# Second attention of a two-layer transformer kernel: scores issued a head earlier, exponentials placed before an eviction, a projection placed a step later

### What is the reference?

```python
# x: (8, 256, 256) after adaptive layernorm; q1, k1, q2, k2: 8 wide per head, v: 16 wide
A1 = causal_sdpa(q1, k1, v)
A2 = causal_sdpa(q2, k2, v)
diff = A1 - lam * A2
diff = diff / sqrt(mean(diff * diff, -1) + EPS)
out = ((1 - LAMBDA_INIT) * diff).transpose(0, 2, 1, 3).reshape(8, 256, 256) @ Wproj
```

### What does the change do?

- PE: `score(b, i + 1)` comes in step i, behind the transposes of head i - 2 and ahead of the values product and of the blocks for other samples. The scores of the next sample's head 0 come in step 15. The first sample's value projection and first scores stand ahead of the loop.
- ACT: in step i the exponentials of head i come ahead of the copy of the transposes of head i - 2. The exponentials go round three buffers where there were two; the third lies in the memory of `pt`, which only the feed-forward stages use.
- The last projection of the sample before moves from step 10 to step 11, and what follows it (`finish`) by one step too, on PE, ACT and DVE.

```diff
@@ -141,7 +141,9 @@
         h = sb("h", [P, 2, CC, T], F32R)
         qk = sb("qk", [P, 2, 2, 2, T], F32R)
         v = sb("v", [P, 2, 2, TT, 512], F32R)
-        pt = sb("pt", [P, 2, 2, TT, T], F32R)
+        with nc.sbuf_tensor("pt", [P, 2, 2, TT, T], F32R) as pt:
+            pass
+        pt_f = sb("pt_f", [P, 2048])
         mask_r = sb("mask_r", [P, P], F32R)
         ident_r = sb("ident_r", [P, P], F32R)
         with nc.sbuf_tensor("ot", [P, 4, 2, T], F32R) as ot:
@@ -198,7 +200,12 @@
             return work[:, (512, 768, 1536, 1792)[k % 4]:][:, 0:T]
 
 
-        pc = work[:, 0:1536].rearrange("p (s m n) -> p s m n", s=2, m=2)
+        pc_places = (work[:, 0:768], work[:, 768:1536], pt_f[:, 0:768])
+
+        def pc(i):
+
+            return pc_places[SCORES_IN[i % H1]].rearrange("p (m n) -> p m n", m=2)
+
         v1 = work[:, 1536:2048].rearrange("p (t n) -> p t n", t=TT)
         ptf = raw[:, 2, 0:768].rearrange("p (s n) -> p s n", s=2)
         x_early = spare[:, 0:512].rearrange("p (t n) -> p t n", t=TT)
@@ -733,6 +740,19 @@
             nc.scalar.activation(warm[:, :], mhalf[:, 0:1], ACT.Exp)
 
             def head_step(b, i, cur=True, prev=True, following=True):
+                if cur:
+                    j = scores_before(i)
+                    if j > i - 3 and (j >= 0 or prev):
+                        act.wait_ge(t_full, at(t_full, b, j))
+                    act.wait_ge(e_max, at(e_max, b, i))
+                    for t in range(TT):
+                        keys = (t + 1) * P
+                        for m in range(2):
+                            last = nc.scalar.activation(pc(i)[:, m, t * P:t * P + keys],
+                                                        scores(i, t)[:, m * keys:(m + 1) * keys], ACT.Exp,
+                                                        bias=nmax1[:, i % 2, t, m:m + 1],
+                                                        accum_out=den1[:, i, t, m:m + 1])
+                        last.then_inc(e_exp, 1)
                 n = i - 2
                 if n >= 0 and cur or n < 0 and prev:
                     act.wait_ge(t_full, at(t_full, b, n))
@@ -743,16 +763,6 @@
                     act.wait_ge(av_done, at(av_done, b - 1, H1 - 1))
                     nc.scalar.activation(v1[:, :, :].rearrange("p t n -> p (t n)"), tr_ps[:, :], ACT.Copy
                                          ).then_inc(v1_ok, 1)
-                if cur:
-                    act.wait_ge(e_max, at(e_max, b, i))
-                    for t in range(TT):
-                        keys = (t + 1) * P
-                        for m in range(2):
-                            last = nc.scalar.activation(pc[:, i % 2, m, t * P:t * P + keys],
-                                                        scores(i, t)[:, m * keys:(m + 1) * keys], ACT.Exp,
-                                                        bias=nmax1[:, i % 2, t, m:m + 1],
-                                                        accum_out=den1[:, i, t, m:m + 1])
-                        last.then_inc(e_exp, 1)
                 if i == PREP_AT and cur:
                     prep(b + 2 * B + 1)
                 if following and i in NARROW_AT:
@@ -761,7 +771,7 @@
                     act.wait_ge(dt_full, at(dt_full, b - 1))
                     nc.scalar.activation(dr[:, 0], tr_ps[:, :].rearrange("p (c n) -> p c n", c=CC), ACT.Copy
                                          ).then_inc(dr_hi, 1)
-                if i == DIFF_AT + 2 and prev:
+                if i == DIFF_AT + 3 and prev:
                     finish(b + 2 * B - 1, tr_ps)
 
             for i in range(H1):
@@ -801,7 +811,7 @@
             tail(0, 1, 2)
             for k in range(EK):
                 if k == 3:
-                    tail(*range(3, DIFF_AT + 3))
+                    tail(*range(3, DIFF_AT + 4))
                 chunk(0, k, prev=False)
             with act.Fori(1, B) as b:
                 for k in range(EK):
@@ -1111,8 +1121,8 @@
                     for t in range(TT):
                         lo, hi = t * P, t * P + (t + 1) * P
                         last = nc.vector.scalar_tensor_tensor(
-                            out=pc[:, n % 2, 0, lo:hi], in0=pc[:, n % 2, 1, lo:hi],
-                            scalar=ratio[:, n % 2, t:t + 1], in1=pc[:, n % 2, 0, lo:hi], op0=ALU.mult, op1=ALU.add)
+                            out=pc(n)[:, 0, lo:hi], in0=pc(n)[:, 1, lo:hi],
+                            scalar=ratio[:, n % 2, t:t + 1], in1=pc(n)[:, 0, lo:hi], op0=ALU.mult, op1=ALU.add)
                     last.then_inc(e_diff, 1)
                 for half in range(2):
                     if i == (H1 // 2 + 1, 0)[half] and (cur, prev)[half]:
@@ -1123,7 +1133,7 @@
                     nc.vector.tensor_tensor(dr[:, 1], tr_ps[:, :].rearrange("p (c n) -> p c n", c=CC),
                                             dr[:, 0].bitcast(F32), ALU.subtract
                                             ).then_inc(dr_lo, 1)
-                if i == DIFF_AT + 4 and prev:
+                if i == DIFF_AT + 5 and prev:
                     finish(b + 2 * B - 1, late=True)
                 if i == OUT_AT + 2 and prev:
                     output(b - 1, 1)
@@ -1251,7 +1261,7 @@
             tail(3, 4, 5)
             for k in range(EK):
                 if k == 3:
-                    tail(*range(6, DIFF_AT + 5))
+                    tail(*range(6, DIFF_AT + 6))
                 chunk(0, k, prev=False)
             with dve.Fori(1, B) as b:
                 for k in range(EK):
@@ -1446,31 +1456,44 @@
                 chunk(B, k, cur=False)
 
 
+            def values(b):
+
+                for t in range(TT):
+                    last = three(tr_ps[:, t * C:(t + 1) * C], lambda j, a: h[:, a, j, t * P:(t + 1) * P],
+                                 lambda j, a: WV1[:, a, j, :], CC)
+                last.then_inc(v1_full, 1)
+
+            def score(b, i):
+
+                g = i // 4
+                if i % 8 == 0:
+                    pe.wait_ge(stack_in[i // 8], at(stack_in[i // 8], b, 5 * 16 - 1))
+                for t in (1, 0):
+                    pe.wait_ge(e_exp, at(e_exp, b, 2 * scores_before(i) + 1 if t else 2 * (i - 2)))
+                    keys = (t + 1) * P
+                    for m in range(2):
+                        nc.tensor.matmul(scores(i, t)[:, m * keys:(m + 1) * keys],
+                                         q_stack(i)[:, m * T + t * P:m * T + (t + 1) * P],
+                                         k_all[:, g, m * T:m * T + keys], start=(m == 0), stop=False,
+                                         skip_group_check=True)
+                    masked = scores(i, t)[:, 0:2 * keys].rearrange("p (m n) -> p m n", m=2)[:, :, keys - P:]
+                    last = nc.tensor.matmul(masked, ident_r[:, :], repeat(mask_r[:, :], 1, 2),
+                                            start=False, stop=True, skip_group_check=True)
+                last.then_inc(e_full, 1)
+
             def head_step(b, i, cur=True, prev=True, following=True):
-                if cur:
-                    g = i // 4
-                    if i % 8 == 0:
-                        pe.wait_ge(stack_in[i // 8], at(stack_in[i // 8], b, 5 * 16 - 1))
-                    for t in (1, 0):
-                        pe.wait_ge(e_exp, at(e_exp, b, 2 * scores_before(i) + 1 if t else 2 * (i - 2)))
-                        keys = (t + 1) * P
-                        for m in range(2):
-                            nc.tensor.matmul(scores(i, t)[:, m * keys:(m + 1) * keys],
-                                             q_stack(i)[:, m * T + t * P:m * T + (t + 1) * P],
-                                             k_all[:, g, m * T:m * T + keys], start=(m == 0), stop=False,
-                                             skip_group_check=True)
-                        masked = scores(i, t)[:, 0:2 * keys].rearrange("p (m n) -> p m n", m=2)[:, :, keys - P:]
-                        last = nc.tensor.matmul(masked, ident_r[:, :], repeat(mask_r[:, :], 1, 2),
-                                                start=False, stop=True, skip_group_check=True)
-                    last.then_inc(e_full, 1)
                 n = i - 2
                 if n >= 0 and cur or n < 0 and prev:
                     pe.wait_ge(e_diff, at(e_diff, b, n))
                     pe.wait_ge(t_ok, at(t_ok, b, n - 1))
                     for k, lo in enumerate((0, P, 2 * P)):
-                        last = nc.tensor.transpose(bank[4][:, k * P:(k + 1) * P], pc[:, n % 2, 0, lo:lo + P],
+                        last = nc.tensor.transpose(bank[4][:, k * P:(k + 1) * P], pc(n)[:, 0, lo:lo + P],
                                                    ident[:, :])
                     last.then_inc(t_full, 1)
+                if cur and i + 1 < H1:
+                    score(b, i + 1)
+                elif cur and following:
+                    score(b + 1, 0)
                 n = i - 3
                 if n >= 0 and cur or n < 0 and prev:
```

(18 more changed lines are left out.)

### What did one profiled run look like?

How to read it: one execution, slowest core, us unless ns; L and a number is a source line. 1 busy time by engine, 2 the same in 40 slices (tenths; PEclk the granted TensorE clock), 3 DMA queues, 4 the chain that set the end, 5 groups by cost and what they waited for, 6 DMA issues and landing times.

```text
span 1513.9 us, 30727 instructions
## 1 busy us (share of the span) xinstructions
PE 1334.6 (88%) x10052; PEld 1270.9 (84%) x10052; DVE 1120.7 (74%) x2721; ACT 817.4 (54%) x2584; POOL 379.4 (25%) x279
## 2 busy tenths in 40 slices
PE   6989999999999999995899578777888777999997
PEld 5989989999999999994899577776877776999997
DVE  5778788787878787876555488888888875566665
ACT  4555555555555555553334377676787773333333
POOL 1003333241506051333200023324321223111111
PEclk9999999999999999997999799898999986999999
DMA  6410001010000000021111544243334400100101
GB/s 224 140 38 16 19 0 32 0 32 0 32 0 14 18 14 18 14 73 42 49 56 42 167 126 119 76 125 93 117 95 118 135 8 21 36 21 21 42 21 35
DMA packets 49324, 84.99 MB, mean 56 GB/s; under 512 B 4832, under 2 KB 23824, under 8 KB 49232
## 3 DMA queue, kind: packets, MB, share of 16 engines
q1 hardware_dynamic: 43648, 62.41, 13.7%
q0 software_dynamic: 5488, 22.01, 4.8%
q10 hardware_dynamic: 144, 0.02, 0.0%
HBM read 56.89 MB, written 30.15 MB: 57 GB/s over the span
## 4 chain that ended last, share of the span: by engine, by line
PE 50%; DVE 31%; issue 10%; ACT 5%; DMA 2%; POOL 1%; DVEq 1%; ACTq 0%; POOLq 0%; SPq 0%
PE bank L1286 39%; DVE nmax L1095 6%; DVE work L1113 4%; DVE work L983 2%; DVE nmax L958 2%; DVE raw L976 2%; ACT bank L666 2%; PE bank L1360 2%; DVE qk L950 2%; PE bank L1458 2%; DVE ratio L1107 1%; PE bank L1300 1%; DVE h L898 1%; PE bank L1463 1%; DVE h L896 1%
## 5 line engine op out<-in xcount | busy, mean ns | idle before, releaser
L1286 PE MATMUL bank<-h,W 128*128 128x256 f32 x3360 | 463.8, 289 | 21.7 <-DVE h L898 15.4
L1286 PEld LDWEIGHTS bank<-h,W 128*128 128x128 f32 x3360 | 431.3, 196 | 26.7 <-issue 21.2
L484 POOL TENSOR_TENSOR raw<-raw 128x660 f32<-128x660 f32 x105 | 172.4, 1642 | 298.7 <-DVE raw L976 294.8
L751 ACT ACTIVATE work<-bank,nmax 128x128 f32<-128x128 f32 (+1 forms) x512 | 208.7, 427 | 42.6 <-DVE nmax L1095 42.4
L1095 DVE TENSOR_REDUCE nmax<-bank 128x2 f32<-128x256 f32 (+1 forms) x256 | 129.7, 548 | 68.2 <-PE bank L1463 67.9
L452 POOL TENSOR_TENSOR rstd<-ve,mhalf 128x2 f32<-128x2 f32 x33 | 24.3, 736 | 478.2 <-DVE ve L874 461.3
L1286 PE MATMUL bank<-qk 128*128 128x256 f32 x768 | 118.1, 290 | 26.5 <-DVE work L983 25.8
L653 ACT ACTIVATE qk<-bank 128x512 fp32r<-128x512 f32 x128 | 76.7, 600 | 114.5 <-PE bank L1286 114.5
L666 ACT ACTIVATE bank<-bank,nmax 128x256 f32<-128x256 f32 x256 | 113.8, 444 | 37.1 <-DVE nmax L958 34.9
L1286 PEld LDWEIGHTS bank<-qk 128*128 128x128 f32 x768 | 100.6, 191 | 38.2 <-issue 38.2
L661 ACT ACTIVATE ot<-bank 128x256 fp32r<-128x256 f32 x128 | 49.3, 385 | 147.0 <-PE bank L1286 147.0
(11 more groups left out here) (176 smaller groups left out, 2705.2 us busy)
## 6 DMA issues: line engine op xcount, KB each, us to landing
stack_rows<-qk SPq DMA_DIRECT2D x64, 256.0 KB, 2.9
x_next<-x_steps SPq DMA_DIRECT2D x32, 256.0 KB, 2.8
W<-stack_rows SPq DMA_DIRECT2D x16, 512.0 KB, 4.2
spare<-x_steps POOLq DMA_DIRECT2D x25, 256.0 KB, 3.1
raw<-wqkv SPq DMA_DIRECT2D x12, 512.0 KB, 4.8
x_steps<-xn SPq DMA_DIRECT2D x24, 256.0 KB, 2.1
v<-stack_rows SPq DMA_DIRECT2D x32, 128.0 KB, 4.4
W<-stack_rows SPq DMA_DIRECT2D x32, 128.0 KB, 4.6
```

The source lines that it names most:

```text
L484: nc.gpsimd.tensor_tensor(decoded, decoded, entries(j), ALU.add).then_inc(pchain, 1)
L751: last = nc.scalar.activation(pc[:, i % 2, m, t * P:t * P + keys], scores(i, t)[:, m * keys:(m + 1) * keys], ACT.Exp, bias=nmax1[:, i % 2, ...
L1286: ins = nc.tensor.matmul(ps, w(j, wp), m(j, mp), start=(first and j == 0 and a == 0), stop=(last and j == n - 1 and a == 2), **kw)
```

### What were the times without the change?

| what | value |
|---|---|
| time, median of 3 runs | 1507.06 us (1504.79 to 1509.33) |
| the profiled execution's own time | 1515.47 us |
| its span in the trace | 1513.9 us |
| busy share of the span: PE, PEld, DVE, ACT, POOL | 88%, 84%, 74%, 54%, 25% |
| chain that ended last, whole span | PE 50%, DVE 31%, issue 10%, ACT 5% |
| granted PE clock, mean of the span | 0.946 |

### What did the forecast say?

No engine is full in the second attention; DVE leads its pipeline and sometimes waits. Saving 4 of 7 us of waits in each of 8 samples, 32 us in all, gave a forecast of 1475 us, between 1458 and 1500.

### Did it help?

Run time went down by 1.6%.

The kernel takes 1485.38 us (median of 4 runs, 1482.54 to 1487.64) where the kernel before, beside it, takes 1508.19 (1504.79 to 1515.24): 22.8 us less, a ratio of 0.9842 with a 95% interval of 0.9801 to 0.9882. The spans of the two traces differ by more, 1513.9 against 1482.5 us, since the profiled execution of before (1515.47 us) was one of its longest.

A forecast was written before the change was run, and what follows sets the result against it.

The forecast's parts named there:

- DVE leads the stage and loses time behind PE's blocks for other samples: Second attention: DVE leads the pipeline, waiting for scores behind PE's blocks some 7 us of about 50 a sample.
- such a block delay DVE still: Second attention: a PE block of 1.7 us would still delay PE by more than a head's slack.
- The sum: Second attention: 4 us saved of 7 us of DVE's waits in each sample, 32 us in all.
- The loop over ACT's copy: Second attention: maxima, 1.66 us exponentials, 0.5 copy, 0.4 transposes, 1.0 scores, 1.0 maxima; 4.8 us with hand-overs for two heads.
- DVE's own pace: Second attention: a head without other work takes 2.2 us from maxima to maxima.
- plain heads lose by it: Second attention: the copy behind the exponentials makes heads without other work 2.4 us each, above DVE's 2.2.
- The projection a step later: Last projection in the second attention: its low part gets a step more to be ready; no size of its own.
- The slower outcome that was named: Second attention: copy's loop sets ten plain heads at 2.7 us, losing 5 us against 3 regained; about 1523 us; slower 0.12.
- PE's busy time in the stage: Second attention: PE's work stays the same under the change.

### Why the prediction came out as it did

The main cause of the measured outcome is PE's order. With the scores issued a head ahead, in the kernel before and with nothing else changed, the kernel took 1480.85 us against 1512.24, a ratio of 0.9786; with the whole change but the scores back in their own step it took 1544.78 against 1515.20, a ratio of 1.0179. DVE's waits for scores in the second attention were 67.9 us before, 25.9 with the change, and 93.7 with the scores put back.

- That DVE leads the stage and loses time behind PE's blocks for other samples was right: between 902 and 1220 us of the traces DVE worked 265.1 us before and 295.0 after. The last projection of 1.7 us cost DVE 2.50 us of waiting before. The forecast let such a block delay DVE still; in the sample looked at after, the longest wait beside it was 0.32 us.
- The sum was 4 us saved of the 7 us that DVE waits in each sample, 32 us in all. By the medians the kernel gained 22.8 us, 2.9 a sample, so this term came out too high. In the two traces the stage gained 30.3 us, 3.8 a sample, but that this is near 4 is luck, as it is the balance of two larger terms. The waits for scores alone gave back 42.0 us, 5.3 a sample, more than was forecast. A term was missing on the other side: DVE's instructions that join the softmaxes took 164.7 us where they had taken 153.8, because more of them ran beside GpSimd's work on SBUF. Some 6 us of that lie beside its subtractions for the experts' weights (what DVE lost beside them went from 8.5 to 14.8 us) and 4 beside its scaling of the heads' output (0.8 to 4.7). One subtraction that was looked at had begun, before the change, while DVE stood and waited for scores. With the subtractions replaced by a shorter copy the changed kernel's ratio fell from 0.984 to 0.973, about 16 us, and DVE's busy time in the stage from 340.3 to 329.2 us.
- The loop over ACT's copy (maxima, exponentials, copy, transposes, scores, maxima) was foreseen at 4.8 us for two heads, against 2.2 us a head as DVE's own pace. One such loop in the trace takes 4.48 us, and the head in it that waited for nothing 2.04; the 2.2 had been read at a head beside which DVE also worked 0.25 us on something else. DVE waited 0.32 us in this loop. That plain heads lose by it throughout is not shown: in four of the sixteen steps of a sample the traces' median distance from a head's maxima to the next is 2.03 to 2.09 us, whichever place the copy has, and all of DVE's waits for scores but the stage's first add up to 12.5 us.
- The runs do put a price on the copy's place. With the copy put back ahead of the exponentials and all else as changed, the ratio was 0.9753 against 0.9840; with the projection where it was before, the copy first gave 0.9786 and the copy behind 0.9874 (the former with two buffers). Both pairs say 0.0087 or 0.0088, about 13 us. Each pair compares two chips, but in opposite directions, so a difference between the chips would have driven them apart. How the price arises is open: in single traces the stage lasts 367.3 us with the copy behind and 367.0 with it first, and DVE stands idle for 27.0 and 26.0 us of it, as its waits for scores fall from 25.9 to 20.3 us but those for the exponentials' sums rise from 0.7 to 7.4. The prediction counted the copy as a small price of the gain; it was a larger one, and the gain did not need it.
- The projection a step later was not given a term of its own. With it put back the ratio was 0.9874 (0.9850 to 0.9899) against 0.9840 (0.9818 to 0.9862); with the copy first, 0.9786 (0.9762 to 0.9810) without the move and 0.9753 (0.9735 to 0.9771) with it. Both point to about 0.3%, 5 us, but the intervals of each pair overlap. In single traces the stage is 10.6 us longer with the projection put back when the copy comes behind, and no longer (366.6 against 367.0 us) when the copy comes first.
- The slower outcome that was named, the copy's loop setting every head at about 1523 us, did not come. The kernel was slower, by 1.8%, when the scores were put back behind PE's blocks, but not in that way: heads without other work still went at 2.05 us there, and most of the time was lost in waits for scores, 64 where the kernel before had 35.

What stays open: the granted clock of PE between 902 and 1220 us rose from 0.90 to 0.97 of full speed, a mean over time at 2.4 and at 1.2 GHz, and PE's busy time in the stage, which the prediction held to be the same, fell from 318.6 to 293.4 us. How much of the gain is the clock's own was not separated; with the scores ahead alone PE was busy for 305.3 us in a stage that was no longer, 366.6 us. What the third buffer does by itself was not tried either.

### What carries over to other kernels?

In a pipeline over engines with fixed programs, put the instruction that the leading engine waits for ahead of any block that nobody waits for yet, and test that reordering alone: here it brought 2.1%, more than the whole change's 1.6%, since of its two companions the copy's place cost 0.9% and the projection's gave perhaps 0.3%. Before moving a copy behind other work, follow who waits for it, and time the move by itself over several runs: here single traces did not show what it cost. When idle time is taken from an engine, look at what ran on the others in that time: work that had met idle time now meets busy time.

### What did the runs show of the hardware?

DVE and GpSimd hold each other up on SBUF. Two joining instructions, each with two inputs in SBUF, took 0.75 us as a rule, 2.93 us beside a GpSimd subtraction of 2.35 us, and 1.59 us beside a GpSimd copy of 1.04 us: DVE's time is its own and GpSimd's together, less 0.2 us. The other way round, a GpSimd copy that took 1.03 us as a rule took 1.33 us in the kernel before where it started, at 1140.99 us, inside one of DVE's joining instructions. The row maxima, which read PSUM alone, kept their length (140.2 us in the stage after, 140.3 before).

The Trainium skill, page "SBUF — State Buffer", section "Who interferes with whom", states that a VectorE instruction with two SBUF inputs contends with a GpSimd instruction that reads SBUF. The Trainium skill, page "SBUF — State Buffer", section "Summary: rules for kernel authors", states that of such a pair the second to issue is blocked until the first has finished. The traces agree that one is held for nearly the whole of the other: 2.93 us is 0.75 plus 2.18, of the subtraction's 2.35 us. Which of them issued first the records' starts do not settle: DVE's pair begins at 931.49 us, the subtraction at 931.52, and it was DVE's that lasted longer.
